# Heads spread by contiguous rows, gates on 128 rows, next sequence's first work inside the attention tail

## What was changed

Q and K weights and biases are reordered at the start so that the projected rows lie by channel within the head, then by head. The first attention's parts are stored once for each place that they take (six stores for Q, six for K, where it was three and three); its loads become three each, every row 16 KB contiguous. The nested attention keeps its stores, and its loads become 8 KB contiguous per row. Keys go first. GpSimd copies only the keys of the first attention; the scores read the queries in place. The gates are computed on 128 rows (head group, chunk, head) of 64 tokens instead of 16 rows of 512; they need 32 small matmuls in the feed-forward, and the 32 that turned beta into columns go. Silu of the next sequence's convolution, the first decays' scans, the first key products and one of four maskings move ahead of or into the first attention's tail and the last layer norm. The later decays' load moves from the end of the nested attention to before its spread.

```diff
-        def spread(eng, b, t, split, wrote, sent, dst, width):
-            parts, order = ((qsp, Q_PARTS), (ksp, K_PARTS))[t]
-            for part in range(3):
-                eng.wait_ge(split.sem, split.at(b, 6 * t + 2 * part + 2))
-                eng.dma_start(part_d[3 * t + part, :, :], parts[part]).then_inc(wrote[3 * t + part].sem, 16)
-            for part in range(3):
-                eng.wait_ge(wrote[3 * t + part].sem, wrote[3 * t + part].at(b, 16))
-                src = part_d[3 * t + part, :, :].rearrange("(g x) t -> x g t", x=width)
-                for i in range(6):
-                    if order[i] == part:
-                        eng.dma_start(dst[width * i:width * i + width, :, :], src).then_inc(sent.sem, 16)
+        def attn_spread(eng, b, t):
+            parts, order, rows_in, k0 = ((qsp, Q_PARTS, QXrow, 6), (ksp, K_PARTS, KXrow, 0))[t]
+            for part in range(3):
+                eng.wait_ge(a_dve.sem, a_dve.at(b, k0 + 2 * part + 2))
+                for i in range(6):
+                    if order[i] == part:
+                        eng.dma_start(head_d[t, 128 * i:128 * i + 128, :], parts[part]).then_inc(a_wr[3 * t + part].sem, 16)
+            eng.wait_ge(f2_mm.sem, f2_mm.at(b, NE))
+            for g in ((0, 1, 2), (0, 2, 1))[t]:
+                for i in (2 * g, 2 * g + 1):
+                    stored = a_wr[3 * t + order[i]]
+                    eng.wait_ge(stored.sem, stored.at(b, stored.per))
+                eng.dma_start(rows_in[16 * g:16 * g + 16, :],
+                              head_d[t, 256 * g:256 * g + 256, :].rearrange("(x g) t -> x (g t)", g=16)
+                              ).then_inc(a_in[t].sem, 16)
+        def nested_spread(eng, b, t):
...
+                        eng.dma_start(rows_in[16 * i:16 * i + 16, :],
+                                      part_d[3 * t + part, :, :].rearrange("(x g) t -> x (g t)", g=8)
+                                      ).then_inc(b_dma.sem, 16)
...
             def gates_in(b):
                 pe.wait_ge(l0_dve.sem, l0_dve.at(b, 3))
-                pe.matmul(ps[6][0:48, :], w("wab"), xn0[:, :], start=True, stop=True).then_inc(ab_mm.sem, 1)
+                for c in range(NC):
+                    for h in range(2):
+                        pe.matmul(ps[6][rows(h), 0:C], wag[:, 64 * h + 56 - 8 * c:64 * h + 120 - 8 * c],
+                                  xn0[:, C * c:C * c + C], start=(c == 0), stop=(c == NC - 1))
+                for c in range(NC):
+                    for h in range(2):
+                        mm = pe.matmul(ps[6][rows(h), C + 8 * c:C + 8 * c + 8], xn0[:, C * c:C * c + C],
+                                       wbt[:, h, :], start=True, stop=True)
+                mm.then_inc(ab_mm.sem, 1)
...
-                for k, name in enumerate(("wq", "wk", "wv")):
+                for k, name in enumerate(("wk", "wq", "wv")):
...
-                pe.wait_ge(a_dma.sem, a_dma.at(b, 12 * 16))
+                pe.wait_ge(a_in[0].sem, a_in[0].at(b, 48))
...
                         if k == 0:
-                            pe.wait_ge(a_kx.sem, a_kx.at(b, 2 * g + 2))
+                            pe.wait_ge(a_kx.sem, a_kx.at(b, g + 1))
                         mm = pe.matmul(ps[PAIR_BANK[p % 3] + i % 2][:, :],
                                        KXe[u][0:48, 512 * (i % 4) + 128 * k:512 * (i % 4) + 128 * k + 128],
-                                       QXe[u][0:48, 512 * (i % 4):512 * (i % 4) + 512], start=True, stop=True)
+                                       QX[0:48, :, 32 * g:32 * g + 32], start=True, stop=True)
...
-                keep_warm(6, 6)
+                keep_warm(4, 6)
+                if follow:
+                    first_keys(b + 1)
                 pe.wait_ge(a_at.sem, a_at.at(b, 4))
                 pe.matmul(ps[4][:, :], w("wo"), att, start=True, stop=True).then_inc(a_wo.sem, 1)
-                if follow:
-                    token_columns(b + 1)
...
-                if follow:
-                    first_keys(b + 1)
+                keep_warm(10)
+                if follow:
                     pe.wait_ge(l_ok.sem, l_ok.at(b * NC + NC + 3, 1))
...
                     ex.then_inc(a_e.sem, 1)
+                if follow:
+                    for i in range(4):
+                        conv_silu(b + 1, i)
                 sc.wait_ge(a_rs.sem, a_rs.at(b, 4))
                 layer_norm(b, 3)
-                spread(sc, b, 1, b_dve, b_wr, b_dma, KH[0:96, :, :], 16)
-                if follow:
-                    for i in range(4):
-                        conv_silu(b + 1, i)
+                nested_spread(sc, b, 1)
...
                 weigh(2)
+                if follow:
+                    first_pair(b + 1, 0)
                 weigh(3)
...
                 if follow:
-                    first_keys(b + 1)
+                    first_keys(b + 1, 1, 4)
...
-                    for half, spread_in in ((KXe, KX), (QXe, QX)):
-                        po.tensor_copy(half[g // 4 % 2][0:48, 512 * (g % 4):512 * (g % 4) + 512].rearrange("a (e t) -> a e t", e=16),
-                                       spread_in[0:48, :, 32 * g:32 * g + 32]).then_inc(a_kx.sem, 1)
+                    po.tensor_copy(KXe[g // 4 % 2][0:48, 512 * (g % 4):512 * (g % 4) + 512].rearrange("a (e t) -> a e t", e=16),
+                                   KX[0:48, :, 32 * g:32 * g + 32]).then_inc(a_kx.sem, 1)
```

More of the change, by code:

```diff
@@ L170, in build @@
         prod = sb("prod", [128, 2, BASE - 1, BASE - 1])
[L172 to L176, removed]
+        ta, tna, tw, tu, tl, EG, gz, gm = (u[:, 64 * i:64 * i + 64] for i in range(8))
+        td = gm
         def conv_out(t):
@@ L210, in build @@
         KXe = [take(2).bitcast(BF16) for _ in range(2)]
-        QXe = [take(2).bitcast(BF16) for _ in range(2)]
-        slot[0] = 33
+        slot[0] += 4
+        slot[0] = 32
         Rb = take(1)
@@ new lines, in nested_spread @@
+        def nested_spread(eng, b, t):
+            parts, order, rows_in, k0 = ((qsp, Q_PARTS, QHrow, 6), (ksp, K_PARTS, KHrow, 0))[t]
+            for part in range(3):
+                eng.wait_ge(b_dve.sem, b_dve.at(b, k0 + 2 * part + 2))
+                eng.dma_start(part_d[3 * t + part, :, :], parts[part]).then_inc(b_wr[3 * t + part].sem, 16)
+            for part in range(3):
+                eng.wait_ge(b_wr[3 * t + part].sem, b_wr[3 * t + part].at(b, 16))
+                for i in range(6):
[3 more added lines that the diff above has]
+                                      ).then_inc(b_dma.sem, 16)
@@ L375, in gate_stores @@
+                sp.wait_ge(gm_st.sem, gm_st.at(b, 16))
                 for e in range(2):
                     for g in range(2):
[L377 to L407, removed]
+                        sp.dma_start(gm_d[e, :, 4 * g:4 * g + 4, :],
+                                     gmx_d[tok_half(e, g), :, 4 * g:4 * g + 4, :]).then_inc(gm_re.sem, 16)
@@ L411, in gate_loads, with last_gammas, gammas @@
                                  ).then_inc(eg_in.sem, 16)
+            def last_gammas(b):
+                sp.wait_ge(gl_st.sem, gl_st.at(b, 16))
+                for e in range(2):
+                    for g in range(2):
+                        sp.dma_start(glB[rows(e), :, 4 * g:4 * g + 4],
+                                     gl_d[tok_half(e, g), :, 4 * g:4 * g + 4].unsqueeze(0).broadcast_to([64, NC, 4])
+                                     ).then_inc(gl_in.sem, 16)
+            def gammas(b, i, c0, c1):
+                sp.wait_ge(gm_re.sem, gm_re.at(b, 64))
+                for e in range(2):
+                    sp.dma_start(QG[rows(e), c0:c1, :, :].rearrange("a c q t -> a (c q t)"),
+                                 gm_d[e, c0:c1, :, :].rearrange("c q t -> (c q t)").unsqueeze(0).broadcast_to([64, (c1 - c0) * S])
+                                 ).then_inc(gm_in[i].sem, 16)
             def diagonal_blocks(b, k):
@@ L502, in _ @@
             sp.dma_start(x0[:, :], x_in[1, :, :]).then_inc(x_in_s.sem, 16)
-            first_decays(0)
+            last_gammas(0)
+            for k in range(2):
+                first_decays(0, k)
             for k in range(2):
@@ L507, in _ @@
                 block_inverses(0, k)
-            gate_loads(0)
+            later_decays(0)
+            gammas(0, 0, 0, 5)
+            gammas(0, 1, 5, NC)
             for b in range(0, B - 1):
@@ L577, in qkv @@
                           start=True, stop=True).then_inc(qkv_mm.sem, 1)
[L579 to L588, removed]
             def keys(n, c, bank, i):
@@ L940, in _ @@
                 pe.wait_ge(b_xn.sem, b_xn.at(b, 1))
-                for k, name in enumerate(("qw", "kw")):
+                for k, name in enumerate(("kw", "qw")):
                     for e in range(NX):
@@ L1104, in first_inverse @@
                     z_out(n, k, 1)
+            o = at["dtb"][0]
+            for h in range(2):
+                for q in range(8):
+                    row = 8 * (1 - h if q < 4 else h) + q
```

(62 more changed lines are left out.)

239 lines of the change are left out of this document (136 added, 103 removed).

## What the kernel has to compute

```python
x = x + gated_delta_net(ln(x))   # depthwise conv + silu; per head, step by step:
                                 #   S = S*exp(g); S += k (beta*(v - S k)); o = S q
                                 # beta = sigmoid(x Wb); g = -exp(A_log)*softplus(x Wa + dt_bias)
x = x + mixture_of_experts(ln(x))      # 15 experts, top 3, and a shared expert
x = x + attention(ln(x))
#   Q = (X@Wq + bq).reshape(N, 16, 512, 8)  a plain reshape: a head is 32 tokens, not 8 channels
#   A = softmax(Q K^T * scale, axis=2); Out = einsum('neab,neax->neax', A, V)
x = x + nested_attention(ln(x))        # 4 token groups use 128, 64, 32, 16 channels; 8 heads of 16
```

## Where the time went without the edit

| what | us |
|---|---|
| median of three runs | 3544.13 |
| profiled execution | 3536.06 |
| its span | 3534.2 |
| PE / VectorE / ScalarE / GpSimd busy | 2673.2 / 1981.9 / 1408.1 / 728.0 |

### Profiler output for the unedited kernel

The page is one execution under the profiler, slowest core; times in us unless marked ns, Lnnn a source line. Parts: engine busy times, 40 slices in busy tenths (PEclk is TensorE's granted clock), DMA queues, the critical chain, the costliest instruction groups (busy, mean ns, idle before and its releaser), DMA issues.

```text
span 3534.2 us, 90998 instructions
## 1 busy us (share of the span) xinstructions
PE 2673.2 (76%) x39684; PEld 1403.9 (40%) x39684; DVE 1981.9 (56%) x3532; ACT 1408.1 (40%) x3042; POOL 728.0 (21%) x828
## 2 busy tenths in 40 slices
PE   3489668897678976778867877778668797687976
PEld 1374125641256412663226522365223652246411
DVE  5446655476543765537655465545665467654354
ACT  2243534435333363333534435343353434344252
POOL 0221211222121221212213122131221212112220
PEclk7699869998699986999879988799887998789987
DMA  2201122011320203202031111311122011220111
GB/s 96 61 14 46 30 54 59 12 52 24 56 63 5 61 16 56 64 4 70 15 72 41 47 28 40 66 21 46 28 49 63 15 46 29 54 55 14 52 24 30
DMA packets 220957, 148.16 MB, mean 42 GB/s; under 512 B 160648, under 2 KB 205704, under 8 KB 215184
## 3 DMA queue, kind: packets, MB, share of 16 engines
q1 hardware_dynamic: 200208, 123.46, 14.6%
q10 hardware_dynamic: 20352, 18.88, 3.7%
HBM read 107.60 MB, written 34.66 MB: 40 GB/s over the span
## 4 chain that ended last, share of the span: by engine, by line
PE 60%; DVE 20%; DMA 8%; issue 6%; ACT 3%; SPq 2%; POOL 1%; ACTq 0%; DVEq 0%; POOLq 0%
PE bank L922 6%; PE bank L631 5%; DMA parts_scratch<-arenaB 4%; PE bank L984 4%; PE bank L910 3%; PE bank L860 3%; PE bank L650 3%; PE bank L851 3%; PE bank L852 3%; PE bank L963 3%; PE bank L576 3%; DMA arenaA<-parts_scratch 2%; PE bank L520 2%; PE bank L998 2%; PE bank L646 2%
## 5 line engine op out<-in xcount | busy, mean ns | idle before, releaser
L1222 ACT ACTIVATE arenaB<-bank,arenaB 128x512 f32<-128x512 f32 x512 | 346.6, 683 | 110.2 <-DVE arenaB L1631 103.6
L1631 DVE TENSOR_REDUCE arenaB<-bank 128x2 f32<-128x1024 f32 x256 | 312.0, 1222 | 111.1 <-PE bank L910 110.9
L1417 DVE TENSOR_TENSOR arenaB<-bank,W 128x256 f32<-128x256 f32 x384 | 159.8, 422 | 367.1 <-PE bank L631 361.2
L910 PE MATMUL bank<-arenaB 48*128 48x512 bf16 x512 | 175.7, 427 | 180.2 <-POOL arenaB L1809 159.7
L631 PE MATMUL bank<-arenaB 64*64 64x64 f32 x6144 | 246.7, 232 | 70.4 <-DVE arenaA L1459 51.7
L1360 DVE SCALAR_TENSOR_TENSOR arenaA<-bank,W,arenaA 128x511 f32<-128x511 f32 (+2 forms) x384 | 286.5, 748 | 21.9 <-ACT arenaA L1077 3.8
L922 PE MATMUL bank<-arenaB 128*1 128x512 f32 x1024 | 273.9, 629 | 27.8 <-DVE arenaB L1636 27.8
L1803 POOL TENSOR_TENSOR arenaB<-arenaB,arenaA 128x512 f32<-128x512 f32 x120 | 151.6, 1269 | 618.3 <-DMA arenaA<-comb_scratch 430.2
L650 PE MATMUL bank<-arenaB 64*64 64x64 f32 x6144 | 248.9, 231 | 35.5 <-issue 20.9
L1090 ACT ACTIVATE arenaB<-bank 128x256 f32<-128x256 f32 x384 | 146.4, 384 | 284.7 <-PE bank L650 223.6
L631 PEld LDWEIGHTS bank<-arenaB 64*64 64x64 f32 x6144 | 218.8, 145 | 95.5 <-DVE arenaA L1459 59.4
(11 more groups left out here) (228 smaller groups left out, 5322.8 us busy)
## 6 DMA issues: line engine op xcount, KB each, us to landing
arenaA<-comb_scratch SPq DMA_DIRECT2D x24, 1280.0 KB, 9.2
l_scratch<-arenaB SPq DMA_DIRECT2D x32, 512.0 KB, 2.6
arenaB<-gamma_scratch SPq DMA_DIRECT2D x16, 1024.0 KB, 10.2
arenaA<-parts_scratch SPq DMA_DIRECT2D x96, 128.0 KB, 5.0
arenaA<-parts_scratch ACTq DMA_DIRECT2D x96, 128.0 KB, 9.3
arenaB<-eg_scratch SPq DMA_DIRECT2D x32, 256.0 KB, 7.6
A<-l_scratch SPq DMA_DIRECT2D x512, 4.0 KB, 1.7
arenaB<-x_scratch SPq DMA_DIRECT2D x512, 4.0 KB
```

The costliest lines, as they stand in the source:

```text
L910: mm = pe.matmul(ps[PAIR_BANK[p % 3] + i % 2][:, :], KXe[u][0:48, 512 * (i % 4) + 128 * k:512 * (i % 4) + 128 * k + 128], QXe[u][0:48, 512 ...
L1222: ex = sc.activation(Ering[i % 8], ps[PAIR_BANK[p % 3] + t][:, :], ACT.Exp, bias=mcol[:, i % 8:i % 8 + 1], scale=-1.0, accum_out=zcol[:, i ...
L1417: ve.tensor_tensor(Wm[:, 4 * g:4 * g + 4, :], group(bank, g).rearrange("a (q t) -> a q t", q=4), mask, ALU.mult).then_inc(w_ev.sem, 1)
L1631: ve.tensor_reduce(mcol[:, 2 * (p % 4):2 * (p % 4) + 2], both(bank), AX, ALU.min).then_inc(a_m.sem, 1)
```

## On the chip

New time over old: 0.9503, so faster.

The kernel takes 3370.47 us after the change (median of four runs, 3361.72 to 3376.53), beside 3547.32 us for the kernel before in the same comparison: a ratio of 0.9503 with a 95% interval of 0.9467 to 0.9538. That is 177 us less; 193 were forecast. The profiled run of after took 3361.7 us, the lowest of the four, with a span of 3359.9 us.

A forecast was written before the change was run, and what follows sets the result against it. PE was taken to carry most of the chain of eight sequences run one after another; savings of 104 + 77 + 12 = 193 us took 3544 to about 3350 us, range 3275 to 3435.

The forecast's parts named there:

- the two places: The two stretches per sequence where PE has nothing to do: waiting for the first attention's heads and for the nested attention's.
- The term of the first attention: Wait for the first attention's heads: 28.7 us chain cut to 15 to 16, 13 us saved eight times, 104 us.
- The clock term: Nested scores: a shorter gap with warming matmuls lifts the clock a little from 0.73, perhaps 12 us in all.
- the nested attention's wait: PE's waits for Silu (15.3 us) and first masks (8.4 us) before nested scores: 11 us saved seven times, 77 us.
- its half: Nested attention: the spread must still land, so about half was kept: 11 us saved, seven times.
- The danger named: First attention's scores: queries read in runs of 32 elements might double 427 ns, adding about 219 us, to about 3570 us.
- small items: 32 beta matmuls leave the path after attention, 32 for the gates enter the feed-forward; said to nearly cancel.

## Afterwards

### Why the prediction was right, and where its terms were wrong

The forecast was 3350 us within 3275 to 3435, and 3370.5 us was measured. The direction, the two places and the rough size were right: of 174 us between the two traces, 141 come from the two stretches per sequence in which the matmul engine waited for heads that had been stored to DRAM and loaded back. That the sum came within 21 us is in part luck. The term of the first attention was 43 us too large and that of the clock 9, while 21 us that were gained in the delta rule were not in it.

**Main cause: the nested attention's wait, 80.5 of 174 us.** The time from the nested projections to the first nested score fell from 239.8 to 159.3 us over eight sequences; 77 us were forecast. The forecast took Silu, scans, products and masks of the next sequence out of this wait and kept about half of it for the spread of the heads, which must still land. The reason was right as far as it went: before the change the first score started 4.5 to 5.5 us after the spread's last load had landed, and the masks held it. But that is 34 us over the run. The other 46 us came because the spread itself landed earlier, 19.2 to 20.6 us into the stretch where it had been 25.2 to 26.7 in the sequences that have a next one. The forecast named nothing for that, so it is luck that its half met the measured size.

The runs show several chains side by side. Before the change Silu could not start before ScalarE had issued the keys' spread, 17.3 us into the stretch; then came the products, and then 8.2 us in which VectorE alternated scans and masks. The spread landed late, beside 1 MB of decays; with that much put back beside it alone, the stretch grew by 35 us. With the moved work put back but keys still first and the decays early, the stretch grew only from 159.3 to 162.9 us. With queries first as well it was 183.2 us, with the decays beside the spread as well 201.8 us, and with the scans behind the products as well 235.1 us, at 3449.6 us of time. The contiguous rows have no measurable share here: with the old 1 KB pieces the stretch was 158.7 us. The change works because it takes all the chains away together.

**The first attention's wait was mis-sized: 104 us forecast, 60.6 measured.** The step that failed is the estimate that of a chain of 28.7 us (last store, loads, copies per head) 15 to 16 us would be left. Measured were 11.49 us for the last store and 6.94 us for the loads, 18.4 in all. The chain of before was also counted too long: it holds eight copies, and the first minimum of the scores, which ends the stretch, did not wait for all of them. From the issue of the last store to that minimum it was 27.2 us before and 19.6 after.

The forecast counted the doubled stores and missed that gates which are done earlier also store earlier. Before the change the gate stores were issued at 1683.57 us, when the heads had landed at 1682.9; after it they are issued from 1183.23, while the queries' stores and loads are on their way until 1202.4. With these stores held back until the queries had landed the kernel took 3346.8 us and the stretch 196.3 us in place of 226.9, a saving of 91 us over before, or 11.4 each where 13 were forecast. Then the chain was 7.41 + 7.60 = 15.0 us, as forecast.

The profile's timeline of the changed kernel shows the collision on the two queues (SPq and ACTq, start and length of the issue):

```profile
1180.53 2.98 ACTq L347 DMA_DIRECT2D heads_scratch<-arenaB  x6
...
1183.23 0.34 SPq L399 DMA_DIRECT2D gamma_by_half<-u  x1
...
1183.62 0.54 SPq L400 DMA_DIRECT2D gl_scratch<-u  x1
...
1189.60 6.65 ACTq L353 DMA_DIRECT2D arenaA<-heads_scratch  x3
1196.06 4.31 SPq L406 DMA_DIRECT2D gamma_scratch<-gamma_by_half  x4
...
1202.49 2.74 PE L943 MATMUL bank<-arenaA,arenaB 48*128 48x512 bf16 x6 [15.32 <-DMA arenaA<-heads_scratch]
```

The 32 KB of gammas issued at 1183.23 were waited for until 1196.06, and the last of the queries' loads, which waits for their last store, was issued at the same moment. The Trainium skill, "DMA: Bandwidth & Descriptors", section "Issuing engines are not separate DMA queues", says that transfers issued by different engines run on the same 16 DMA engines and interleave; the trace agrees, for the last data packets of both end together, at 1190.8 and 1190.5.

But sharing the engines is not what made the stores late. With the gate stores beside them, the last data packet of the queries' stores ended 6.6 to 7.5 us after the last of them was issued; with the gate stores late, 6.7 to 7.4 us. What differs is the completion: it came 3.9 to 7.0 us after that packet in the changed kernel's seven sequences with gate stores, 0.5 us after it in the eighth, and 0.4 to 0.8 us with the gate stores late. The Trainium skill, "DMA: Bandwidth & Descriptors", section "Queues, rings and completion order", says that a semaphore's increment lands only after every earlier write of that DMA engine, across its queues; the trace agrees with that. The write that is long in landing is, by the trace, the column of 128 values of 4 bytes: with no spread under way it took 7.6 to 9.2 us, the 32 KB store issued ahead of it 1.5 us in all but one case (3.4), and the one behind it 8.0 to 9.6. Before the change the same 512 bytes were stored from 16 rows of 8 values and landed in 1.4 us in the median. No run moved or reshaped the column alone, so that it is the culprit among the three stores is read from the times and not tested.

**What the parts of the first attention's gain are.** With the old 1 KB pieces and single stores the stretch was 249.8 us (23 us more), with the queries copied again 241.8 (15 more). If the two add up, the remaining 23 of the 60.6 us were not isolated: keys go first, and the gates are narrower. The trace of before shows that the gates could matter: VectorE was busy with them until 1685.55, so its first minimum, at 1686.78, could not have started more than 1.2 us earlier, whatever the loads did.

**The danger named did not come.** Reading the queries in place, in runs of 32 elements, was to double the score matmul of 427 ns in the worst case. It takes 428 ns, and 427 with the queries copied again.

**A term that was not in the forecast: 21.3 us in the delta rule.** The forecast had small items cancel. In the trace of before, PE stops in the middle of a group of matmuls at the start of the next sequence, for 5.46 us in which it waits for nothing that the profile shows. This is the timeline of before:

```profile
1417.08 1.09 SPq L400 DMA_DIRECT2D arenaB<-gamma_scratch  x2
1418.22 1.25 SPq L405 DMA_DIRECT2D glB<-gl_scratch  x2
1419.50 1.24 SPq L409 DMA_DIRECT2D arenaA<-eg_scratch  x2
...
1422.92 0.63 PE L650 MATMUL bank<-arenaB 64*64 64x64 f32 x15
1429.01 1.01 PE L650 MATMUL bank<-arenaB 64*64 64x64 f32 x14 [5.46 <-issue]
```

The DMA engines' share was 1.02 from 1423 to 1430, and in this window the trace has a transfer of 16 KB on an instruction queue from 1425.99 to 1427.36. The other sequences show the same: in each of the seven that have a next one, PE stops for 2.4 to 5.7 us within 15 us of the output projection, 31.4 us in all, and goes on 1.3 to 1.7 us after such a 16 KB transfer has ended. After the change 1 MB of these loads runs earlier and the gammas come in two portions; no such stop at this place is longer than 1.3 us. From the output projection to the second chunk's first residual matmul, the stretch went from 33.6 to 27.8 us in the mean of seven sequences, 41 us in all. The feed-forward, with the 32 matmuls for the gates in it, gave 1.0 us each back, and some 13 us over the run went in the chunks between; why stays open. The Trainium skill, "Runtime: NRT & Kernel Launch", section "Instruction fetch mechanics", says that an engine refills its instruction memory by DMA in blocks of 16 KiB; the trace's 16,384-byte transfers agree. That a late block stopped PE is read from the times, seven of seven, and not tested by a run.

**The clock term was too large.** 12 us were forecast from a higher clock in the nested scores. The granted clock there is 0.76 of full speed (1291.4 to 1341 us of after) beside 0.73 before, and the stretch from the first nested score to the output projection gained 2.6 us over the run. The setup costs 3.4 us more up to the first attention.

### What to carry to other kernels

Several chains can fill the same wait, and undoing or removing one of them alone can show far less than its share: here the moved work undone alone cost 4 us and the place of the decays alone 35 us of a stretch in which all of them together are worth 76. Look for every chain that ends near the same moment, and price the next one that remains: before the change the spread landed only 5 us ahead of the masks. When work is pulled ahead, also follow its stores: gates that finished 26 us earlier in their stretch (9.3 us after the projections began, 35.2 before) sent their small stores beside the very transfer that the change was to shorten, and holding them back gave 24 us more. When a transfer lands late, look at when its last data packet ended: here the data were in time and only the completion was late.

### What the runs showed of the hardware that was not expected

- A store of 128 values of 4 bytes, 512 bytes in all, took 7.6 to 9.2 us to land with no spread beside it; from 16 rows of 8 values the same bytes took 1.4 us in the median.
- With that store and two of 32 KB beside it, a large store on another queue moved its data no later (6.6 to 7.5 us against 6.7 to 7.4), but its completion came 3.9 to 7.0 us after the last data packet in place of 0.4 to 0.8. Which of the three stores does it was not tested.
- Rows of 8 or 16 KB instead of pieces of 1 KB helped in one spread and not in the other: 2.9 us per sequence for the first attention, with its stores doubled, and nothing for the nested one.
- Matmuls that read 16 runs of 32 bf16 elements each are as fast as those that read 512 in a row (428 and 427 ns).
- While loads filled the DMA engines, PE stopped in the middle of its work for 2.4 to 5.7 us in each of seven sequences and went on 1.3 to 1.7 us after a 16 KB transfer of the instruction queue; with 1 MB of the loads moved away no such stop was longer than 1.3 us.
